# Three edits to a one-core fusion kernel: a mask for the absolute value, a reordered start, a closing step in blocks

**Profile.** How to read it: one execution, slowest core, us unless ns; L and a number is a source line. 1 busy time by engine, 2 the same in 40 slices (tenths; PEclk the granted TensorE clock), 3 DMA queues, 4 the chain that set the end, 5 groups by cost and what they waited for, 6 DMA issues and landing times.

```text
span 247.3 us, 4625 instructions
## 1 busy us (share of the span) xinstructions
PE 226.0 (91%) x1546; PEld 128.0 (52%) x1546; DVE 167.1 (68%) x485; ACT 148.0 (60%) x300; POOL 102.1 (41%) x93
## 2 busy tenths in 40 slices
PE   7689799698889999999978999998999999999991
PEld 5578577475776765644324433542433445445440
DVE  2779587999999999999999791849023553213121
ACT  4677978885674775344546806592843655673640
POOL 3000233778852529156865253415146043333333
PEclk9959999999999999999999999999999999999997
DMA  7671000000000000026000933920900025601001
GB/s 187 140 252 67 0 3 0 0 3 0 5 0 3 0 3 0 3 71 189 1 0 19 243 86 96 243 42 7 248 6 0 0 48 144 158 1 32 0 3 32
DMA packets 15239, 14.42 MB, mean 58 GB/s; under 512 B 8528, under 2 KB 13680, under 8 KB 15088
## 3 DMA queue, kind: packets, MB, share of 16 engines
q1 hardware_dynamic: 14640, 13.66, 21.8%
q10 hardware_dynamic: 576, 0.47, 0.7%
HBM read 12.87 MB, written 1.25 MB: 57 GB/s over the span
## 4 chain that ended last, share of the span: by engine, by line
PE 54%; DVE 23%; issue 9%; ACT 5%; SPq 4%; POOL 2%; DMA 1%; POOLq 0%; ACTq 0%; DVEq 0%
PE ps L1223 22%; PE ps L1236 17%; ACT arena L585 3%; DVE stat L747 3%; DVE trig L862 2%; DVE scaled L952 2%; DVE y L852 2%; PE ps L1169 2%; DVE xn L771 1%; DVE k L780 1%; DVE vc L842 1%; SPq L411 1%; PE ps L973 1%; DMA attw<-in_attw 1%; PE ps L1011 1%
## 5 line engine op out<-in xcount | busy, mean ns | idle before, releaser
L697 ACT ACTIVATE arena<-ps,cols 128x768 f32<-128x768 f32 (+1 forms) x80 | 73.5, 990 | 30.6 <-PE ps L1223 26.3
L1223 PE MATMUL ps<-xt,w 64*128 64x384 f32 (+1 forms) x320 | 66.2, 544 | 0.2 <-DVE mem L872 0.2
L523 POOL TENSOR_TENSOR acc<-acc,scaled 128x384 f32<-128x384 f32 (+1 forms) x35 | 40.3, 1153 | 55.7 <-DVE scaled L952 54.8
L1236 PE MATMUL ps<-arena,w 128*64 128x384 f32 (+1 forms) x320 | 62.1, 534 | 0.5 <-DVE scaled L952 0.5
L952 DVE SCALAR_TENSOR_TENSOR scaled<-ps,b_col,wide 128x384 f32<-128x384 f32 (+1 forms) x35 | 23.2, 669 | 48.2 <-PE ps L1236 48.1
L484 POOL TENSOR_TENSOR rstd<-vare,minus_half 128x6 f32<-128x6 f32 (+1 forms) x15 | 24.8, 1652 | 46.3 <-DVE vare L756 46.1
L1223 PEld LDWEIGHTS ps<-xt,w 64*128 64x128 f32 x320 | 28.9, 186 | 26.3 <-issue 10.8
L1236 PEld LDWEIGHTS ps<-arena,w 128*64 128x64 f32 x320 | 21.5, 136 | 37.0 <-issue 29.2
L511 POOL TENSOR_TENSOR cum<-cum,turn_n 128x544 f32<-128x544 f32 x8 | 11.2, 1398 | 9.6 <-DVE cum L856 9.6
L721 DVE SCALAR_TENSOR_TENSOR arena<-arena,cols 128x108 f32<-128x108 f32 (+1 forms) x36 | 9.2, 312 | 5.3 <-ACT arena L550 5.1
L585 ACT ACTIVATE arena<-ps,negmax 72x144 f32<-72x144 f32 x32 | 11.6, 375 | 1.0 <-DVE negmax L812 1.0
(11 more groups left out here) (158 smaller groups left out, 365.0 us busy)
## 6 DMA issues: line engine op xcount, KB each, us to landing
wide<-rows_of SPq DMA_DIRECT2D x24, 192.0 KB, 4.1
wide<-rows_of SPq DMA_DIRECT2D x16, 256.0 KB, 6.0
w<-in_w SPq DMA_DIRECT2D x1, 1024.0 KB, 5.2
out<-res SPq DMA_DIRECT2D x6, 96.0 KB, 1.9
h0s<-in_txt SPq DMA_DIRECT2D x1, 512.0 KB, 5.9
w<-in_w SPq DMA_DIRECT2D x1, 512.0 KB, 6.0
out<-res SPq DMA_DIRECT2D x4, 128.0 KB, 3.3
arena<-in_x_a SPq DMA_DIRECT2D x2, 144.0 KB, 3.6
```

What stands on the lines that cost most here:

```text
L523: pool.tensor_tensor(acc[:, g % 2, 0:128 * GW[g]], acc[:, g % 2, 0:128 * GW[g]], scaled[:, i % 2, 0:128 * GW[g]], ALU.add).then_inc(S["acc ...
L697: act.activation(hidden_e[:, i % HIDDEN, 0:2 * n].rearrange("p (h t) -> p h t", h=2), ps[:, b:b + 2, 0:n], ACT.Gelu, bias=col("b1", 2 * e ...
L1223: ins = pe.matmul(ps[:, bank("expert", i) + h, 0:n], w1[r, c:c + 128], xt[r, GC[g]:GC[g] + n], start=True, stop=True)
L1236: ins = pe.matmul(ps[64 * h:64 * h + 64, bank("expert_out", i), 0:n], w2[:, 2 * (i % E) + j, :], hidden_e[:, (2 * i + j) % HIDDEN, n * h:n ...
```

**Starting point.**

| | us |
|---|---|
| median of three runs | 248.64 |
| the profiled execution | 249.06 |
| span of its trace, first to last instruction | 247.3 |
| PE, DVE, ACT, POOL busy | 226.0, 167.1, 148.0, 102.1 |
| mean granted TensorE clock, share of full | 0.979 |

**Task.**

```python
h = tok(x)                       # 2x2 stride-2 conv -> 144 tokens of 64, softmax attention within an image
h = concat([h, txt], axis=1)     # 272 positions x 64, 16 images
h = h + attn(layernorm(h))       # below
h = h + ffn(layernorm(h))        # 8 experts, top 2 by gate logits, exact gelu

# in attn:
key_phase   = tanh(tanh(x @ Wk1 + bk1) @ Wk2 + bk2) * pi
query_phase = tanh(tanh(x @ Wq1 + bq1) @ Wq2 + bq2) * pi
mem  = cumsum(cos(key_phase) * v) , cumsum(sin(key_phase) * v)
retrieved = (mem_real * cos(query_phase) + mem_imag * sin(query_phase)).sum(2) / sqrt(positions * 32)
# in ffn:
for e in range(8):
    out += w_dense[:, e:e+1] * (gelu(x @ W1[e] + b1[e]) @ W2[e] + b2[e])
```

**Patch.** There are three parts.

1. `phase_abs` becomes one `tensor_scalar` with a bitwise AND on `trig` seen as int32, with a column `keep` of masks: 0x7FFFFFFF for the cosine rows, -1 for the others. POOL fills `keep` with three memsets before the ones that `zeros` counts; the first `phase_abs` waits for `zeros`.
2. The order at the start: ACT does the keys of the first two pairs ahead of the third set's `tap0`; DVE does the row maximum of pair 0 ahead of `taps:5`; `ln2_w` goes on ACT from ahead of `exps:0` to behind `keys:5`, on PE from behind `scores:1` to behind `val:5`, `ln2_wc` to behind ACT's `val:5`; the warm-keeping matmuls ahead of `val:6` go from five to two. No bank is changed.
3. The closing step of the last group: the last expert's DVE instruction is cut into three of 128 columns, POOL's last addition is left out, and PE adds `acc` (seven experts) and `scaled` (the eighth) by two matmuls against the identity per block, into three banks. DVE adds block by block. One of the last two stores is started by ACT.

```diff
+CLOSING = (2, 3, 4)
 PLAN = {                               # one line each; the rest is only wrapped anew
     "pe": order("""
-qk:0 qk:1 spare:3 scores:0 scores:1 ln2_w:0 qk:2 qk:3 val:0 probs_t:0 val:1 qk:4 scores:2 mix:0 val:2 qk:5
+qk:0 qk:1 spare:3 scores:0 scores:1 qk:2 qk:3 val:0 probs_t:0 val:1 qk:4 scores:2 mix:0 val:2 qk:5 val:3 val:4
...
+        keep = sb("keep", [128, 1], I32)
...
+        def store_of(g, h):
+            dst = out[COLS * h + GC[g]:COLS * h + GC[g] + 128 * GW[g], :]
+            src = res[:, cut(g)].rearrange("p (w h d) -> p w h d", h=2, d=64)[:, :, h, :]
+            return dst.rearrange("(w p) d -> p w d", p=128), src
...
-                    for h in range(2):
...
+                    for h in range(2 if i < NG - 1 else 1):
+                        sp.dma_start(*store_of(i, h)).then_inc(S["stored"], 16)
...
+            link(pool.memset(keep[:, :], -1))
+            pool.memset(keep[0:32, :], 0x7FFFFFFF)
+            link(pool.memset(keep[64:96, :], 0x7FFFFFFF))
...
-                elif stage == "expert_out" and i % E > 0:
+                elif stage == "expert_out" and 0 < i % E and i < E * NG - 1:
...
+            act.wait_ge(S["out_sb"], NG)
+            act.dma_start(*store_of(NG - 1, 1)).then_inc(S["stored"], 16)
...
-                    dve.scalar_tensor_tensor(out=t, in0=t, scalar=col("sign"), in1=t, op0=ALU.mult, op1=ALU.max)\
-                        .then_inc(S["ph_abs"], 1)
+                    if i == 0:
+                        dve.wait_ge(S["zeros"], 1)
+                    bits = t.bitcast(I32)
+                    dve.tensor_scalar(bits, bits, keep[:, 0:1], None, ALU.bitwise_and).then_inc(S["ph_abs"], 1)
...
+                    if i == E * NG - 1:
+                        for w in range(GW[g]):
+                            c = slice(128 * w, 128 * w + 128)
+                            dve.scalar_tensor_tensor(out=total[:, c], in0=ps[:, bank("expert_out", i), c], scalar=b2_col[:, e:e + 1],
+                                                     in1=wide[:, g % 2, e, c], op0=ALU.add, op1=ALU.mult).then_inc(S["last_sb"], 1)
+                        continue
...
+                    if i == NG - 1:
+                        for w in range(GW[i]):
+                            c = slice(GC[i] + 128 * w, GC[i] + 128 * w + 128)
+                            dve.wait_ge(S["last_mm"], w + 1)
+                            ins = dve.tensor_tensor(res[:, c], ps[:, CLOSING[w], 0:128], res[:, c], ALU.add)
+                        ins.then_inc(S["out_sb"], 1)
+                        continue
...
+                    if i == NG - 1:
+                        pe.wait_ge(S["acc_sb"], added(i, E - 2))
+                        last = (E * NG - 1) % 2
+                        for w in range(GW[i]):
+                            take(CLOSING[w], "out_sb", NG)
+                            pe.matmul(ps[:, CLOSING[w], 0:128], acc[:, i % 2, 128 * w:128 * w + 128], ident[:, :],
+                                      start=True, stop=False)
+                        for w in range(GW[i]):
+                            pe.wait_ge(S["last_sb"], w + 1)
+                            pe.matmul(ps[:, CLOSING[w], 0:128], scaled[:, last, 128 * w:128 * w + 128], ident[:, :],
+                                      start=False, stop=True).then_inc(S["last_mm"], 1)
+                        continue
```

More of the change, by code:

```diff
@@ L21 @@
 F32R = mybir.dt.float32r
+I32 = mybir.dt.int32
 ACT = mybir.ActivationFunctionType
@@ L140 @@
[L140 to L154, removed]
@@ new lines @@
+content:4 mix_gate:2 recall:0 gate_z:2 h0_t:4 memory:1 hidden:3 hidden:4 memory:2 phases:3 phases:4 recall:1
+xn_t:3 xn_t:4 combine:0 content:5 mix_gate:3 memory:3 content:6 norm_s:0 content:7 mix_gate:4 attn_out:0
+hidden:5 hidden:6 hidden:7 phases:5 phases:6 gate_z:3 gate_z:4 memory:4 values:2 phases:7 recall:2 recall:3
+memory:5 memory:6 recall:4 recall:5 xn2_t:0 values:3 values:4 route:0 expert:0 memory:7 expert:1 logit_t:0
+values:5 expert:2 expert:3 expert:4 combine:1 expert_out:0 expert_out:1 recall:6 combine:2 recall:7 norm_s:1
@@ L181 @@
     "act": order("""
-tap0:0 fold_t:0 tap0:1 tap0:2 keys:0 keys:1 fold:0 ln2_w:0 exps:0 ln2_wc:0 exps:1 keys:2 keys:3 probs_t:0
-val:0 val:1 keys:4 mix:0 val:2 exps:2 keys:5 probs_t:1 base:0 mix:1 probs_t:2 exps:3 h0_t:0 keys:6 mix:2 val:3
-val:4 val:5 val:6 probs_t:3 exps:4 mix:3 val:7 xn_t:0 exps:5 probs_t:4 gate_h:0 keys:7 h0_t:1 mix:4 probs_t:5
-gate_t:0 bias_t:0 mix:5 exps:6 h0_t:2 exps:7 xn_t:1 hidden:0 probs_t:6 gate_h:1 phases:0 mix:6 probs_t:7
-h0_t:3 gate_t:1 trig:0 hidden:1 mix:7 hidden:2 xn_t:2 phases:1 phases:2 gate_h:2 trig:1 recall:0 h0_t:4
@@ L187 @@
-gate_t:2 trig:2 hidden:3 hidden:4 phases:3 phases:4 recall:1 xn_t:3 trig:3 xn_t:4 gate_h:3 trig:4 norm_s:0
-gate_h:4 hidden:5 hidden:6 phases:5 phases:6 hidden:7 gate_t:3 gate_t:4 trig:5 phases:7 trig:6 recall:2
-recall:3 recall:4 recall:5 xn2_t:0 trig:7 route_f:0 expert:0 expert:1 expert:2 expert:3 expert:4 route_t:0
-recall:6 recall:7 norm_s:1 expert:5 weights_t:0 norm_s:2 expert:6 expert:7 expert:8 expert:9 expert:10 xn2_t:1
-expert:11 route_f:1 expert:12 expert:13 expert:14 expert:15 route_t:1 expert:16 weights_t:1 xn2_t:2 expert:17
@@ L197 @@
-expert:59 expert:60 expert:61 expert:62 expert:63 expert:64 expert:65 expert:66 expert:67 expert:68 expert:69
-expert:70 expert:71 expert:72 expert:73 expert:74 expert:75 expert:76 expert:77 expert:78 expert:79
+tap0:0 fold_t:0 tap0:1 keys:0 keys:1 tap0:2 fold:0 exps:0 exps:1 keys:2 keys:3 probs_t:0 val:0 val:1 keys:4
+mix:0 val:2 exps:2 keys:5 ln2_w:0 probs_t:1 base:0 mix:1 probs_t:2 exps:3 h0_t:0 keys:6 mix:2 val:3 val:4
+val:5 ln2_wc:0 val:6 probs_t:3 exps:4 mix:3 val:7 xn_t:0 exps:5 probs_t:4 gate_h:0 keys:7 h0_t:1 mix:4
@@ new lines @@
+probs_t:5 gate_t:0 bias_t:0 mix:5 exps:6 h0_t:2 exps:7 xn_t:1 hidden:0 probs_t:6 gate_h:1 phases:0 mix:6
+probs_t:7 h0_t:3 gate_t:1 trig:0 hidden:1 mix:7 hidden:2 xn_t:2 phases:1 phases:2 gate_h:2 trig:1 recall:0
+h0_t:4 gate_t:2 trig:2 hidden:3 hidden:4 phases:3 phases:4 recall:1 xn_t:3 trig:3 xn_t:4 gate_h:3 trig:4
+norm_s:0 gate_h:4 hidden:5 hidden:6 phases:5 phases:6 hidden:7 gate_t:3 gate_t:4 trig:5 phases:7 trig:6
+recall:2 recall:3 recall:4 recall:5 xn2_t:0 trig:7 route_f:0 expert:0 expert:1 expert:2 expert:3 expert:4
```

57 lines of the change are left out of this document (35 added, 22 removed).

**Forecast.** The start waits, DVE bounds the middle, the end is serial. 0.9 + 1.4 + 0.75 = 3.05 us off the profiled 249.06 gives 246.0; that execution lies 0.42 above the median, so 245.6 (244.6 to 246.6; 8 in 10: 243.3 to 247.4).

**Outcome.** The edit saved 1.2% of the run time.

The changed kernel against the kernel before, on one chip: 0.9875 [0.9832, 0.9918], a ratio of times with its 95% interval; all ratios below are given so. The forecast was 245.6 us against 248.64, a ratio of 0.988. The comparison leaves out executions more than 1.5% above the fastest of the same kernel, and here they are half. The four were 244.94, 246.12, 249.61 and 249.77 us, at a mean granted TensorE clock of 0.999, 0.992, 0.966 and 0.966; those of before had a median of 248.57 (247.92 to 249.27). So the number came out, and the time is not that of every execution. The undisturbed picture comes from a kernel with two insertions, `fill_both`, further down.

A forecast was written before the change was run, and what follows sets the result against it.

The forecast's parts named there:

- The mask: DVE's eight 128x544 instructions: 480 ns each for 780, held ones ending about 0.3 behind POOL; 1.4 us gained.
- gives more: Rival on DVE's mask: not held by POOL, about 2.4 us gained, 244.6; up to 4.0, 243.0; chance 0.20.
- slow mask: Rival on DVE's mask: int32 at the scan's 1.29 us and held, kernel slower at 250.1; chance 0.05.
- the first rival: Same as "gives more": DVE no longer waits at 61.7 (0.85) and 70.6 (0.7); middle 243.9; chance 0.20.
- The closing step: Last group's end: matmuls on acc and DVE by blocks finish 0.4 us earlier, stores 0.35; 0.75 us gained.
- The store term: Last two stores: 0.90 us of issues in a row on SP, one moved to ACT; counted as 0.35 us.
- The prediction's lower case: Last two stores: nothing gained from issuing one on ACT if the transfers and not the issues set the end.
- The start: Start order: DVE and pair 2's exponentials 1.6 us earlier, ln2_w on ACT takes back 0.7; 0.9 us gained.
- what it gains is idle time: DVE up to pair 2's row maximum: idles of 0.97 and 1.15 us removed, 0.5 wait left; 1.6 us gained.
- the start gives nothing: Rival at the start: PE at 1.2 GHz or ACT's dense queue sets the pace; 246.5 us; chance 0.15.
- The clock: Rival where PE idles 1.57 us before 31.47: clock falls to 1.2 GHz, about 3 us lost, 248.6; chance 0.08.
- the prediction's own signs of being wrong: Int32 at 700 ns or more, a clock below 1.00 behind 20 us, or pair 3's exponentials where they were.

The follow-up runs named there:

- fill_both: Changed kernel with five more warm-keeping matmuls ahead of val:5 and four ahead of values:0 on PE: 0.9851, five executions from 244.28 to 244.89 us, one 247.65.
- fb_nomask: fill_both with before's absolute value on DVE in place of the integer mask: 0.9887, six executions from 245.68 to 245.84 us, one of 248.78.
- mask_only: The kernel before with the integer mask alone: 0.9938, six executions from 247.15 to 248.43 us.
- closing_only: The kernel before with only the closing turn by blocks and the second store on ACT: 0.9977 [0.995, 1.0004].
- start_fill: The kernel before with the new start order and five more warm-keeping matmuls ahead of val:5: 0.9953, five executions from 246.33 to 246.94 us, six from 249.73 to 253.09.
- before_warm: The kernel before with five more warm-keeping matmuls ahead of qk:1 and four ahead of ln2_w on PE: 0.9992, nine of twelve executions from 247.4 to 247.8 us.
- start_only: The kernel before with the change's PE, DVE and ACT orders for the start alone: 0.9995, twelve executions from 247.81 to 253.49 us.
- fill_gap: The changed kernel with five more warm-keeping matmuls ahead of val:5 on PE: 0.9815, four executions from 244.3 to 244.53 us, one of 251.2.
- spare5: The changed kernel with five warm-keeping matmuls in place of two behind ln2_w on PE: 0.991, four executions from 245.58 to 247.11 us, two at 250.57 and 250.65.

**Why the prediction was right, and where its sum was not.**

**The mask (forecast 1.4): right, by its steps.** 480 ns were forecast, 497 measured; the held ones end 0.30 behind POOL, as forecast; worth 1.34 us in `fb_nomask` and 1.5 in `mask_only`. The split holds as well: 1.1 up to pair 4, nothing in pairs 5 and 6 and 0.3 in pair 7 were forecast, 1.26, nothing and 0.24 were read from `mask_only`. The rivals "gives more" and "slow mask" are out: the form is held by POOL, and it is not slow. Three slips in the working changed nothing: the row at 61.71 is an instruction with two inputs, so that of the two rows named only 127.90 spoke of the new form; the waits of the first rival, 0.85 and 0.7, are 1.55 us, and how they make "2.4" is not worked out; the middle of 244.6 and 243.0 is 243.8. The Trainium skill's rule (SBUF — State Buffer, "Who interferes with whom"), that a DVE instruction in a two-port mode and one on GpSimd block each other, agrees with the pair at 72.32, which ended 0.30 us behind POOL.

**The closing step (forecast 0.4 + 0.35): near in sum, with one term mis-sized.** The engines gave 2.95 - 2.39 = 0.56 in place of 0.4. The twelve records took 243.96 + 0.83 - 243.18 = 1.61 us (1.65 forecast). The store term was too high: two queues issue at once, 0.37 and 0.47 beside each other, and the span still ends 2.69 behind DVE instead of 2.77, a gain of 0.08. The prediction's lower case, that the issues do not set the end, is nearly what happened. Together that is 0.64 us by the traces; by medians the part is 0.6 (`closing_only`) to 0.8.

**The start (forecast 0.9): the order about right, the clock left out.** With the clock kept up behind 20 us all parts give 248.7 (before, beside `fill_both`, with its low clock at the start) - 244.43 = 4.3 us; less 1.34 and 0.64 to 0.8, the start's share is 2.1 to 2.3, and `start_fill`'s executions at full or nearly full clock say the same (248.7 - 246.6). The step that failed is "what it gains is idle time": it counted the idle of DVE and left out that the clock of 0.50 in the earlier trace rows could itself go, a term of about 1.1 us put at nothing. The stretch from 9 to 12 us, ahead of the fall, shows what PE did there, before and then after:

```profile
9.00:12.00 3.00, 1.25 (x10) 1.14 (x12) 2.80 (x11) 2.27 (x8) 0.00 (x0) 0.96 0.19 33
```
```profile
9.00:12.00 3.00, 2.18 (x22) 1.54 (x22) 2.70 (x10) 2.80 (x11) 0.00 (x0) 1.00 0.14 19
```

PE was busy 1.25 us in before and 2.18 in the changed kernel, which has the keys earlier, and its clock stayed up, as in nine of the ten profiles with the new order. That the busier PE is the reason is not shown: in `fb_nomask`'s profile PE was busy 2.31 us in this stretch, and the clock fell at 14.4. `before_warm` prices the clock alone at 1.32 us at pair 2 and about 1.1 us at the end. Against `before_warm` the new order itself gives 21.09 - 19.07 = 2.02 us at pair 2 (1.6 to 2.2 by the nine profiles; forecast 1.6) and 28.16 - 26.74 = 1.42 at pair 3 (forecast 0.9). From pair 2 to pair 3 it takes 7.67 us in place of 7.07, so `ln2_w` on ACT took 0.60 back (forecast 0.7). At the end 247.69 - 246.66, the median of `start_fill`'s five quickest, leaves 1.0 us to the order, near the 0.9 that was forecast. The rival "the start gives nothing" came true for `start_only`, but not by its mechanism: the exponentials were early, and the clock took it back later.

**The clock (a rival at 0.08): in most executions it is what happened.** It named the place, PE's wait before 31.47, and a time of 248.6. The fall came 2.5 us earlier in time, at the same place in PE's queue, where the moved `ln2_w` now waits, 1.83 in place of 1.57 us. One of the prediction's own signs of being wrong, a clock below 1.00 behind 20 us, so came up. A second fall at 46.8, which the prediction did not have, costs more. The changed kernel's executions fall into three groups: 244.84 and 244.94 at 0.999; 246.12 and 246.34 at 0.992; 249.5 to 251.4 at 0.966 and 0.959. The profile of 0.966 holds (1 - 0.60) x 4.1 + (1 - 0.50) x 13.4 = 8.3 us of full-clock time lost, and (1 - 0.966) x 247.8 = 8.4: the two stretches are all of it. A clock of 0.992 is 2.0 us lost, about the first stretch alone (1.6), though no profile shows an execution at 0.992. By these numbers the first fall costs some 1.3 us of time and both 4.7, an estimate. The prediction's "against it", that PE idled there before at full clock, was no protection: `before_warm`, whose gap is 1.56 us, shows 0.72 from 28 to 33:

```profile
28.00:33.00 5.00, 3.44 (x19) 3.20 (x18) 2.82 (x14) 3.41 (x15) 0.63 (x1) 0.72 0.00 0
...
30.13 2.45 PE L948 MATMUL ps<-ones 128*128 128x128 f32 x10 [1.56 <-ACT res L580]
```

That a long gap makes the fall likely is shown by `fill_gap` against the changed kernel, one insertion apart, and by `spare5`, whose matmuls stand behind the gap instead. It does not bring the fall every time, since two of the changed kernel's ten executions ran at 0.999. Nor is it shown that the lengthening from 1.57 to 1.83 us did it: before, `mask_only` and `closing_only` have the gap of 1.57 in their profiles and no fall behind it, but all three had been at the low clock between 12 and 20 us, and `before_warm`, which had not, fell behind 1.56. In the five kernels that hold all of the start and the filled first gap with at least one other part (`fill_gap`, `fill_both` and the three made from it), 26 of 29 executions are at 0.994 or more; in the changed kernel two of ten. `start_fill`, with neither of the other parts, has only four of twelve there. With the second gap filled too no execution of 24 is below 0.985; with the first alone one of five (`fill_gap`) and six of twelve (`start_fill`) are at 0.971 or less.

The forecast of 245.6 lies between the first two groups, and the time that the comparison took, 0.9875 of 248.57, is 245.5. Two errors made it so: a start some 1.2 us too small, and a fall left out of the sum. That the number came out is luck; the order of the start, the mask and the engines' part of the closing step are not.

**What stays open.** Why the same gaps bring a fall in some executions and not in others: `fill_gap` has gaps of 0.92 and 0.78 us near 44 with the clock at 1.00, as before has near 47, and `start_fill` has 0.93 and 0.78 and falls. Why the clock fell at the start in one profile of ten with the new order is open too.
